# Input rows carried whole: 4608 bytes per partition in place of the 4356 that are used

## What was changed

The loads of patches bring all 4608 bytes of a row, and write the whole slot; the source of a load is then one contiguous piece of 576 KB in memory, where it was 128 rows with gaps of 252 bytes. The windows that the convolution reads are as before.

```diff
         def patch(p):
-            return xT[:, XP * slot(p):XP * slot(p) + XN]
+            return xT[:, XP * slot(p):XP * slot(p) + XP]
...
                 need(sp, conv_done, 2 * (p - XS) + 2)
-                sp.dma_start(patch(p), blocks[p // PAIRS, p % PAIRS, :, 0:XN]).then_inc(x_loaded[p % XS], 16)
+                sp.dma_start(patch(p), blocks[p // PAIRS, p % PAIRS]).then_inc(x_loaded[p % XS], 16)
...
-            act.dma_start(patch(0), blocks[0, 0, :, 0:XN]).then_inc(x_loaded[0], 16)
+            act.dma_start(patch(0), blocks[0, 0]).then_inc(x_loaded[0], 16)
```

## The computation

```python
# x: (16, 64, 256, 256) float32; depthwise 7x7, 5x5 and 3x3 with padding 3, 2, 1
xm = _dwconv(x, w7, b7, 3) + _dwconv(x, w5, b5, 2) + _dwconv(x, w3, b3, 1)
y = jnp.mean(xm, axis=(2, 3))
y = jax.nn.relu(y @ fc1_w.T + fc1_b)
y = jax.nn.sigmoid(y @ fc2_w.T + fc2_b)
x_se = xm * y[:, :, None, None]
out = jnp.einsum('nchw,oc->nohw', x_se, w1x1[:, :, 0, 0]) + b1x1[None, :, None, None]
return out + x
```

## The kernel as it stood

| | before |
|---|---|
| time, median of 3 | 382.89 us (381.73 to 386.81) |
| profiled execution, its own time | 386.05 us |
| its span, slowest core | 384.3 us (cores 372.2 to 384.3) |
| TensorE busy | 340.8 us (89%) |
| VectorE busy | 158.1 us (41%) |
| ScalarE busy | 100.0 us (26%) |
| moved by DMA | 108.24 MB, mean 282 GB/s |
| queue of SyncE's loads | 22772 packets, 73.51 MB, 65.6% of 16 engines |
| queue of the stores | 4976 packets, 34.29 MB, 23.2% of 16 engines |

### Its profile

The page is one execution under the profiler, slowest core; times in us unless marked ns, Lnnn a source line. Parts: engine busy times, 40 slices in busy tenths (PEclk is TensorE's granted clock), DMA queues, the critical chain, the costliest instruction groups (busy, mean ns, idle before and its releaser), DMA issues.

```text
span 384.3 us, 7090 instructions; the slowest of 8 cores (372.2 to 384.3 us)
## 1 busy us (share of the span) xinstructions
PE 340.8 (89%) x3106; PEld 115.2 (30%) x3106; DVE 158.1 (41%) x159; ACT 100.0 (26%) x263; POOL 6.1 (2%) x23
## 2 busy tenths in 40 slices
PE   6799999999999999999999998979998879877530
PEld 2333333333333323333333332323332222212100
DVE  0200000000000454555555542544469999975950
ACT  1134334434443613333333331333330000000000
POOL 6000000000000000000000000000000000000000
PEclk9789999999999999999999998999999687665755
DMA  7798989695955559999999999999999999999995
GB/s 120 251 265 232 265 247 299 181 313 167 318 174 171 161 189 298 290 337 314 325 322 320 330 328 307 300 318 291 324 331 329 298 322 314 333 318 327 354 368 217
DMA packets 27778, 108.24 MB, mean 282 GB/s; under 512 B 10788, under 2 KB 10980, under 8 KB 19556
## 3 DMA queue, kind: packets, MB, share of 16 engines
q1 hardware_dynamic: 22772, 73.51, 65.6%
q10 hardware_dynamic: 4976, 34.29, 23.2%
HBM read 73.54 MB, written 34.24 MB: 281 GB/s over the span
## 4 chain that ended last, share of the span: by engine, by line
PE 65%; DMA 29%; DVE 2%; issue 1%; DVEq 1%; ACTq 0%
PE ps_conv L540 52%; DMA xT<-in_blocks 13%; DMA xres<-in_residual 10%; PE ps_mix L561 9%; DMA out_tiles<-xres 6%; PE ps_conv L561 2%; DVE Y L413 1%; PE ps_mix L574 1%; DVE xres L421 1%; DVEq L52 1%; PE ps_mix L517 0%; PE ps_mix L512 0%; ACTq L379 0%; PE ps_mix L515 0%; PE ps_mix L569 0%
## 5 line engine op out<-in xcount | busy, mean ns | idle before, releaser
L540 PE MATMUL ps_conv<-xT,boxes 64*64 64x512 f32 (+3 forms) x2048 | 234.3, 608 | 8.3 <-DMA xT<-in_blocks 8.3
L368 ACT ACTIVATE Y<-ps_conv,cbias 128x512 f32<-128x512 f32 x128 | 91.3, 728 | 183.4 <-PE ps_conv L540 95.7
L540 PEld LDWEIGHTS ps_conv<-xT,boxes 64*64 64x64 f32 (+3 forms) x2048 | 80.7, 127 | 159.0 <-issue 150.3
L421 DVE SCALAR_TENSOR_TENSOR xres<-ps_mix,ob,xres 128x1024 f32<-128x1024 f32 x40 | 49.4, 1277 | 78.5 <-PE ps_mix L561 76.4
L413 DVE STREAM_TRANSPOSE Y<-Y 128x1024 f32<-128x1024 f32 x62 | 73.4, 1223 | 0.0
L561 PE MATMUL ps_mix<-Y,w 32*64 32x512 f32 x736 | 62.1, 685 | 9.0 <-DVE Y L413 8.9
L456 DVE TENSOR_TENSOR ps_mix<-sums,fc1s 128x248 f32<-128x248 f32 x2 | 0.8, 425 | 109.0 <-ACT Y L368 108.9
L561 PE MATMUL ps_conv<-Y,w 32*64 32x512 f32 x256 | 32.3, 866 | 7.4 <-DVE Y L413 7.4
L561 PEld LDWEIGHTS ps_mix<-Y,w 32*64 32x64 f32 x736 | 18.4, 143 | 51.6 <-issue 44.5
L368 ACT ACTIVATION_READ_ACCUMULATOR Y<-ps_conv,cbias 128x1 f32 x128 | 24.7, 193 | 0.0
L561 PEld LDWEIGHTS ps_conv<-Y,w 32*64 32x64 f32 x256 | 8.8, 169 | 29.7 <-issue 23.9
(11 more groups left out here) (40 smaller groups left out, 19.7 us busy)
## 6 DMA issues: line engine op xcount, KB each, us to landing
xT<-in_blocks SPq DMA_DIRECT2D x63, 544.5 KB, 6.0
xres<-in_residual SPq DMA_DIRECT2D x23, 1024.0 KB, 23.5
out_tiles<-xres ACTq DMA_DIRECT2D x23, 1024.0 KB, 12.1
late<-in_residual SPq DMA_DIRECT2D x9, 1024.0 KB, 38.7
out_tiles<-late ACTq DMA_DIRECT2D x9, 1024.0 KB, 19.7
boxes<-slides_scratch SPq DMA_DIRECT2D x60, 56.0 KB, 4.6
xres<-in_first SPq DMA_DIRECT2D x2, 336.0 KB, 5.9
slides_scratch<-xres SPq DMA_DIRECT2D x2, 294.0 KB
```

What stands on the lines that cost most here:

```text
L368: nc.scalar.activation(kept(n, c + a, h), ps_conv[:, (2 * p + a) % 4].rearrange("p (j m k) -> p m k j", j=JB, k=2), ACT.Identity, bias=cbi ...
L421: nc.vector.scalar_tensor_tensor(out=part_, in0=banks[:, 2 * b:2 * b + 2].rearrange("p t e -> p (t e)"), scalar=ob1[:, 0:1], in1=part_, op ...
L540: last = mm(ps_conv[HALF * j:HALF * j + reach, (2 * p + a) % 4], taps, window, start=(rb == 0 and t == 0), stop=(rb == 1 and t == 1))
```

## On the chip

The kernel needs nearly the same time, 0.48% more.

The changed kernel took 385.44 us (median of 20 runs, 383.71 to 412.38) beside 383.51 us before (20 runs, 381.48 to 413.24). Disturbed executions, the two above 410 us among them (in that of the changed kernel the granted clock of one die was 0.78 to 0.82, that of the other 0.92), are left out of every ratio in this document, though not of the medians. The ratio is 1.0048, with a 95% interval of 1.0025 to 1.0071: the change costs 0.0048 x 383.5 = 1.8 us, between 1.0 and 2.7. That is clear of noise and far inside 2%.

A forecast was written before the change was run, and what follows sets the result against it. TensorE's convolution was taken to set the pace up to about 190 us, then the bytes left for the DMA engines. 382.9 + 1.5 + 0.3 = 384.7 us; predicted 384.5, 8 times in 10 between 380.5 and 389.

The forecast's parts named there:

- the bytes of the late loads: Some 15 loads issued behind 190 us: 32.3 KB more each, 0.48 MB, at 319 GB/s 1.5 us.
- the rest: The 0.3 us added to the sum beside the late bytes; first load and TensorE's waits were allowed some tenths.
- early bytes cost nothing: Early stretches, DMA engines at 0.85 and 0.79: the extra bytes fit into their idle share and cost nothing.
- no row gets cheaper by the change: Input loads: no transfer or instruction is removed and no row gets cheaper; 2.06 MB are added over 64 loads.
- The rival that the prediction named: Input loads: 4356-byte rows move at a worse rate, 299 GB/s against 326; time about 380 us; no chance of its own.
- the border: From about 190 us on the DMA engines are full, and the bytes left from there set the end.
- The first load: The load in front of everything, 7.05 us, grows by some tenths at most.
- TensorE's waits for input loads: 8.3 us in all; may grow by a few tenths, partly hidden in the same queue.

## Review

### Why the prediction was right, and where one of its steps missed

The main cause of the outcome: the change adds 32.3 KB to each of 64 input loads, and those of them that come when the DMA engines are already full push back everything behind them. The kernel went from 383.51 to 385.44 us, a ratio of 1.0048 (1.0025 to 1.0071), that is 1.8 us. With rows shortened by 1008 bytes, four times what the change adds, in the early loads alone (patches 5 to 38, 4.39 MB less) the time did not move: a ratio of 1.0016 (0.9975 to 1.0057). With the same done to the 9 loads after them (1.16 MB less) the kernel got 4.7 us faster (1.4 to 8.1), and with the last 16 (2.06 MB less) 5.2 us (2.3 to 8.1). With 444 added bytes per row in place of 252, out of a source with gaps, it got 4.9 us slower (3.4 to 6.3). And the bytes of the change itself, out of a source that keeps its gaps, made the mean of the eight cores' spans 2.0 us longer (1.4 to 2.5). That mean scatters less than the time of the slowest core (0.8 us, beside 1.3 to 1.6); it moved by -0.1 us (-0.6 to 0.5) with the early rows shortened.

- The forecast was 384.5 us, 1.6 us over the 382.9 of before; its sum, 1.5 us for the bytes of the late loads and 0.3 for the rest, came to 384.7. The measured difference is 1.8 us. Direction and size are right; that the sum meets it to a tenth is luck, since one of its counts was wrong (below).
- That early bytes cost nothing, since they fit into idle time of the DMA engines, was right. The DMA engines moved 267.3 GB/s from 20 to 105 us with the change and 258.4 before (means over the cores, at shares of 0.891 and 0.865), while TensorE stayed busy for 84.2 to 85.0 of the 85 us on each core; and 4.39 MB less in the early loads brought nothing.
- That no row gets cheaper by the change was right within what was measured: the same 27778 packets, and 2.8% more busy time in the load queue for 2.8% more bytes. The rival that the prediction named, that rows of 4356 bytes move at a worse rate than whole ones (it gave about 380 us), is refuted: the kernel did not get faster, and over all cores the early stretch gives 258.4/0.865 = 299 GB/s at full share before and 267.3/0.891 = 300 with the change. This quotient is good to some per cent only (a kernel whose early rows are those of before gave 290), but the rival wanted 326. By the Trainium skill, "DMA: Bandwidth & Descriptors", section Specifications, transfers of 512 bytes and more run at line rate; both row lengths are well above that, and these rates agree with it.
- The step that missed is the border: the DMA engines were taken to be full from 190 us on, so 15 late loads were counted (14 go out behind it). The row on which it rested, 0.79 from 105 to 190 us, was a mean of 0.55 up to 144 us and 0.99 from there. The 40 slices of the page of before, whose DMA line stands at 9 tenths from the sixteenth (144 us) on, had it. Shortening the rows of 9 loads that go out between 141 and 179 us was worth 4.7 us (1.4 to 8.1), where this step wanted nothing; by the mean over the cores it was 4.2 us (1.7 to 6.6). Counted rightly it is 24 loads, 0.77 MB, 2.4 us at 320 GB/s. The measured 1.8 us (1.0 to 2.7) holds the 2.4 as well as the 1.5, which is why the wrong count did not show in the sum.
- The first load, for which some tenths were allowed, was 6.58 us on the slowest core with the change and 7.05 us on that of before: nothing shows. TensorE's waits for input loads, for which a few tenths were allowed, went from a mean of 5.5 us over the cores to 6.1, in one execution each. That cannot be told from scatter: the kernel with the early rows shortened, whose late loads are those of before, gave 6.0. Large changes of the late loads do show: 1.4 us with the last 16 shortened, 9.1 us with 444 bytes added to every row.

What is not settled: whether a small part of the change's cost comes from its source without gaps. A source packed without gaps, with the bytes of before, gave a ratio of 1.0041 (1.0001 to 1.0081), that is 1.6 us, but only 0.6 us (-0.5 to 1.6) by the mean over the cores; with a gap of 4 bytes per row the ratio was 0.9975 (0.9935 to 1.0015). The added bytes alone, out of a source with gaps, gave a ratio of 1.0013 (0.9975 to 1.0052), and whole rows in the late loads alone 1.0019 (0.9978 to 1.0060): by the slowest core both hold the change's 1.8 us, and also nothing. By the mean over the cores both are clear of nothing, 2.0 us (1.4 to 2.5) and 1.6 us (0.7 to 2.5).

### What to carry to other kernels

Bytes cost what their stretch makes them cost: before pricing some, look for the time from which the DMA engines are full up to the end, and count only what is issued behind it. Look for that time in fine slices, since one row over a long stretch can be the mean of an idle and a full one. Where an effect is too small to be placed, enlarge it in one part of the work at a time: four times the bytes in a part of the loads told what the change itself could not. And where the time of the slowest core scatters as much as the effect, look at the mean of all cores' spans as well: here it scattered by 0.8 us in place of 1.3 to 1.6, and told a cost of 2.0 us from nothing where the slowest core could not.

### What the runs showed that was not expected

- The rate of the DMA engines at full share is not a constant to better than some per cent. From 20 to 105 us, over the eight cores of one execution each, it was 258.4/0.865 = 299 GB/s before and 300 with whole rows, but 258.9/0.893 = 290 in the kernel with whole rows in the late loads alone, whose early rows are those of before. With rows of 3348 bytes it was 220.6/0.784 = 281. Rows of 4356 and 4608 bytes show no difference beyond that scatter; whether the shorter ones are a little dearer per byte stays open.
- The same load of 544.5 KB took a median of 4.9 us up to 144 us and 17.4 us behind it, a factor of 3.6, once 1 MB tiles went through the same queue.
- The noise is as large as the effect: beside the kernels with gaps in the source the kernel before itself lay between 382.2 and 389.6 us in 33 of its 34 runs, and ratios with 12 runs of the changed kernel came with intervals of plus or minus 0.4%. The quotient of two medians can lie away from the ratio by as much: 388.13/385.47 = 1.0069 beside 1.0019 with whole rows in the late loads alone, and 385.56/385.3 = 1.0007 beside 1.0041 with the packed source.
